# A cross-and-deep recommendation kernel: a constant summed on VectorE, transposes moved later, squares moved earlier

## What was changed

- The sums of `w2 @ be1` over the eight blocks of a row are made by VectorE (eight operations on 128x512 fp32 values), and TensorE only sums over the partitions, with four fp32 matmuls by a column of ones at step 110. This and the pass over `w2` that finds row maxima move from tile 2 to tile 1.
- Of the transposes of the next tile, group 2 goes from step 141 to 145, group 3 from 145 to 148, and group 4 from 149 to step 2 of the next tile. ScalarE's eighth result of a tile is now taken ahead of the next tile's last group.
- Between tile 0 and tile 1 ScalarE sums tile 1's squares ahead of taking tile 0's results; the last four of those come after two groups of tile 1.
- VectorE's `scale_w2` comes three `y_block`s later in one tile.

```diff
+        shift_tmp = spread[:, 1, :, :].rearrange("p i r -> p (i r)")[:, 0:L2]
...
-        SHIFT2_AT = {60: 0, 70: 1, 80: 2, 90: 3}
-        TURN_AT = {112: 0, 114: 1, 141: 2, 145: 3, 149: 4}
+        SHIFT2_AT = 110
+        TURN_AT, TURN_OWN = {112: 0, 114: 1, 145: 2, 148: 3}, {2: 4}
...
-            relu_h1(0, range(M1))
             sum_squares(1)
-            for g in range(GROUPS):
+            relu_h1(0, range(TB))
+            for g in range(2):
+                upper(1, g)
+            relu_h1(0, range(TB, M1))
+            for g in range(2, GROUPS):
                 upper(1, g)
...
                     relu_h1(t, [6])
-                    for g in range(2, GROUPS):
+                    for g in range(2, GROUPS - 1):
                         upper(t + 1, g)
                     relu_h1(t, [7])
+                    upper(t + 1, GROUPS - 1)
...
                 v.tensor_reduce(part2[:, 0:1], gw1[:, :], AX.X, ALU.add, apply_absolute_value=True)
+                link(v.tensor_scalar(shift_tmp, w2_raw[:, 0, :], e1[:, 0:1], None, ALU.mult))
+                for k in range(1, M1):
+                    link(v.scalar_tensor_tensor(out=shift_tmp, in0=w2_raw[:, k, :], scalar=e1[:, k:k + 1], in1=shift_tmp,
+                                                op0=ALU.mult, op1=ALU.add))
+                dve.sem_inc(s_w2e, 1)
+
+            def second_bounds():
                 dve.wait_ge(s_shift2, 1)
...
+                    if t == 1:
+                        second_weights()
...
-                    if t == 2:
-                        second_weights()
                 h1_statistics(t, range(5))
+                if t == 1:
+                    second_bounds()
...
-                if t == 2 and n in SHIFT2_AT:
-                    m = SHIFT2_AT[n]
-                    pe.wait_ge(s_w2, 16)
-                    last = shift(side[:, SH2:SH2 + M2], w2_raw, e1, M1, [m])
-                    if m == M2 - 1:
-                        last.then_inc(s_shift2, 1)
+                if t == 1 and n == SHIFT2_AT:
+                    pe.wait_ge(s_w2e, 1)
+                    for m in range(M2):
+                        last = mm(side[:, SH2 + m:SH2 + m + 1], shift_tmp[:, m * PT:(m + 1) * PT], ones[:, 0:1],
+                                  start=True, stop=True)
+                    last.then_inc(s_shift2, 1)
...
+                if t > 1 and n in TURN_OWN:
+                    turn(t, TURN_OWN[n])
```

More of the change, by code:

```diff
@@ L247, in wide_cross_mlp @@
         s_h1in = [sem(f"s_h1in{j}") for j in range(N2)]
-        s_shift2, s_shift2r = sem("s_shift2"), sem("s_shift2r")
+        s_w2e, s_shift2, s_shift2r = sem("s_w2e"), sem("s_shift2"), sem("s_shift2r")
         s_2ask, s_2sum, s_h2s = sem("s_2ask"), sem("s_2sum"), sem("s_h2s")
@@ L928, in _ @@
                     lower_h(t - 1)
+                    for g in range(2, 5):
+                        y_block(c, g)
                     if t == SEEN1 + 2:
                         scale_w2()
-                    for g in range(2, 5):
-                        y_block(c, g)
-                    if t == 2:
-                        second_weights()
                 h1_statistics(t, range(5))
+                if t == 1:
+                    second_bounds()
                 tile_scale(t + 1)
@@ L1224, in dots @@
                     pe.wait_ge(s_rownum, t // 2)
-                if g == 0 and t == 3:
+                if g == 0 and t == 2:
                     pe.wait_ge(s_shift2r, 1)
```

## The program it belongs to

```python
emb = emb_tables[jnp.arange(NT)[None, :], categorical_input]          # 2048 x 26 x 90
x = jnp.concatenate([emb.reshape(2048, -1), numerical_input], axis=1) # 2048 x 2353
h = _bn(jax.nn.relu(x @ w1.T + b1), g1, be1)                          # 2353 -> 1024
h = _bn(jax.nn.relu(h @ w2.T + b2), g2, be2)                          # 1024 -> 512
h = h @ w3.T + b3                                                     # 512 -> 256
xc = x
for i in range(3):
    s = xc @ cross_alphas[i]
    xc = xc * s[:, None] + cross_bias[i] + xc
z = _bn(jnp.concatenate([xc, h], axis=1), bn_g, bn_b)
return jax.nn.sigmoid(z @ wf.T + bf)
```

## The kernel as it stood

| what | us |
|---|---|
| time, median of 3 runs (lowest to highest) | 717.0 (715.86 to 717.18) |
| profiled execution, its own time | 716.58 |
| profiled execution, span | 714.6 |
| TensorE (PE) matmul busy | 636.3 (89%) |
| VectorE (DVE) busy | 478.2 (67%) |
| ScalarE (ACT) busy | 316.0 (44%) |
| GpSimd (POOL) busy | 440.6 (62%) |
| the 416 gathers on GpSimd: busy, and idle ahead of them | 394.3, and 131.6, of which 126.2 "issue" |

### Profiler output for the unedited kernel

The page is one execution under the profiler, slowest core; times in us unless marked ns, Lnnn a source line. Parts: engine busy times, 40 slices in busy tenths (PEclk is TensorE's granted clock), DMA queues, the critical chain, the costliest instruction groups (busy, mean ns, idle before and its releaser), DMA issues.

```text
span 714.6 us, 21747 instructions
## 1 busy us (share of the span) xinstructions
PE 636.3 (89%) x9484; PEld 572.2 (80%) x9484; DVE 478.2 (67%) x1375; ACT 316.0 (44%) x510; POOL 440.6 (62%) x453
## 2 busy tenths in 40 slices
PE   0059699997999999999999999999999999899993
PEld 0049599997999999999999999999999965454453
DVE  5879244757484865858496666749475889888764
ACT  0076455233534643463455245435533445333463
POOL 5777777777777777777777777777730002114174
PEclk9999889999999999999999999999999999999995
DMA  8963545544553535355445454545320476348500
GB/s 308 405 148 38 106 68 106 100 76 65 110 134 42 136 39 137 39 136 108 69 69 107 71 109 69 123 54 139 39 54 3 149 291 258 139 146 309 217 12 1
DMA packets 25631, 84.52 MB, mean 118 GB/s; under 512 B 9904, under 2 KB 10304, under 8 KB 21184
## 3 DMA queue, kind: packets, MB, share of 16 engines
q0 software_dynamic: 13312, 19.20, 24.6%
q1 hardware_dynamic: 12224, 63.94, 23.0%
HBM read 57.68 MB, written 25.42 MB: 116 GB/s over the span
## 4 chain that ended last, share of the span: by engine, by line
PE 75%; DVE 11%; POOL 6%; ACT 4%; issue 3%; DMA 1%; SPq 0%; DVEq 0%; POOLq 0%
PE acc L1179 18%; PE acc L1181 18%; PE acc L1180 18%; PE tp L1210 5%; PE yb L1255 4%; POOL nat L413 3%; DVE xT_sb L757 2%; POOL arena L440 2%; ACT xT_sb L467 2%; PE tp L1179 2%; PE tp L1180 2%; PE tp L1181 2%; PE side L1186 1%; PE tiny L1176 1%; PE side L1218 1%
## 5 line engine op out<-in xcount | busy, mean ns | idle before, releaser
L413 POOL DMA_INDIRECT nat<-table,index x416 | 394.3, 948 | 131.6 <-issue 126.2
L1179 PE MATMUL acc<-xT_sb,arena 128*128 128x128 f16 x2304 | 405.8, 220 | 3.3 <-DVE xT_sb L757 3.3
L1180 PE MATMUL acc<-xT_sb,arena 128*128 128x128 f16 x2304 | 405.8, 220 | 0.0
L1181 PE MATMUL acc<-xT_sb,arena 128*128 128x128 f16 x2304 | 405.8, 220 | 0.0
L1179 PEld LDWEIGHTS acc<-xT_sb,arena 128*128 128x128 f16 x2304 | 228.5, 99 | 4.1 <-DVE arena L765 4.1
L1180 PEld LDWEIGHTS acc<-xT_sb,arena 128*128 128x128 f16 x2304 | 226.9, 98 | 1.5
L1181 PEld LDWEIGHTS acc<-xT_sb,arena 128*128 128x128 f16 x2304 | 226.8, 98 | 0.0
L479 ACT ACTIVATE arena<-acc,vec_sb,iv_h 128x128 f32<-128x128 f32 x128 | 57.7, 458 | 182.6 <-PE acc L1267 179.9
L827 DVE SCALAR_TENSOR_TENSOR yb<-spread,vec_sb,yb 128x256 f32<-128x256 f32 x304 | 126.8, 482 | 7.1 <-PE yb L1255 5.5
L421 POOL TENSOR_TENSOR arena<-arena 128x512 f16<-128x512 f32 x16 | 24.4, 1527 | 129.2 <-ACT arena L614 129.2
L467 ACT ACTIVATE xT_sb<-tp,sc_x 128x512 f16<-128x512 f32 (+1 forms) x77 | 49.6, 665 | 84.0 <-DVEq L750 59.5
(11 more groups left out here) (284 smaller groups left out, 892.4 us busy)
## 6 DMA issues: line engine op xcount, KB each, us to landing
x_spill<-nat SPq DMA_DIRECT2D x10, 1176.5 KB, 5.8
arena<-w1t SPq DMA_DIRECT2D x4, 2048.0 KB, 17.7
h_spill<-arena SPq DMA_DIRECT2D x16, 512.0 KB, 3.5
nat<-table,index POOLq DMA_INDIRECT x416
arena<-h_spill SPq DMA_DIRECT2D x3, 2048.0 KB, 8.2
xt_spill<-xT_sb SPq DMA_DIRECT2D x4, 1216.0 KB, 5.6
nat<-xt_spill SPq DMA_DIRECT2D x4, 1216.0 KB, 6.5
w_raw<-x_spill SPq DMA_DIRECT2D x4, 1176.5 KB, 5.7
```

Of the source, the lines that this page charges most:

```text
L413: nc.gpsimd.indirect_dma_start(nat[:, s, f * E:(f + 1) * E], None, table_rows, bass.IndirectOffsetOnAxis(ap=index[:, t, f:f + 1], axis=0), ...
L1179: mm(out, w(0), x(0), start=first, stop=False)
L1180: mm(out, w(0), x(1), start=False, stop=False)
L1181: return mm(out, w(1), x(0), start=False, stop=last)
```

## Measured

Faster: a run takes 0.76% less time than it did.

The changed kernel took 710.76 us (median of 10 runs, 709.51 to 711.2) against 716.12 us for the kernel before in 10 runs that include its first three (712.57 to 717.59). The ratio is 0.9924, with a 95% interval of 0.991 to 0.9939: 5.4 us less. The profiled execution took 710.64 us with a span of 708.7 us, 5.9 us less than before, at a mean granted TensorE clock of 0.973 (before 0.974).

A forecast was written before the change was run, and what follows sets the result against it. TensorE was taken to set the first layer's pace, with GpSimd's gathers close behind and capping the gain at 6 to 7.5 us; with one 0.8 us wait removed later, 717.0 - 7.4 gave 709.6 us, range 707.0 to 713.0.

The forecast's parts named there:

- more time would be freed than the gathers let through: First layer: about 15 us of TensorE time freed, but tile 15's transposes come only 6 to 7.5 us earlier.
- The later transposes: First layer: moving transposes later removes most of 7.5 us of TensorE waits for VectorE, 0.3 to 0.8 us a tile.
- The pieces of that sum: TensorE's freed 15 us: tile 2's four 1.73 us sums (6.9 us), the squares wait, VectorE waits, less new costs.
- the wait of 3.0 us for the squares: Between tiles 0 and 1 TensorE waits until 82.56 us; squares made earlier give back about 3 us.
- The forecast microsecond of delay at step 110: Tile 1: VectorE's new work, some 11 us, fits its idle time but may delay step 110 by a microsecond.
- The four sums over partitions: On TensorE, replacing tile 2's four sums: a quarter of one old piece each by the count, about 0.9 us together.
- the rest of the freed time would turn into waits for gathers: Last tiles of the first layer: freed time beyond 6 to 7.5 us becomes gather waits, about a microsecond each tile.
- The gathers do not move: GpSimd, first layer: 416 gathers keep their pace of 0.94 + 0.31 us, the last issued at 526.26 us.
- The lag between the last gather's issue and its use: End of tile 15's gathers: issued at 526.26 us, the last should land between 528.5 and 530 us; tile 0 showed 3.7 us.
- one wait of 0.8 us for VectorE would still go behind that point: After tile 15's first transposes: one further TensorE wait of 0.8 us is removed.
- the later layers would move along: Layers after the first: they shift earlier with it, for a sum of 717.0 - 7.4 us.
- The granted clock did not fall for the new waits: Slower case: TensorE waits over 1 us every tile, its clock falls to half, about 721 us; chance of slower 0.04.

## Looking back

### Why the prediction was right, and where its size was off

The prediction was 709.6 us (707.0 to 713.0); the time was 710.76. The main cause of the measured gain, and of its limit, is the pace of the gathers: GpSimd issues 416 of them one after the other, at the same pace before and after the change (one every 1.25 us). The change freed enough on TensorE to run into them, and from then on the first layer ended when they did. With 20 of the 416 gathers left out the changed kernel took 700.7 us instead of about 711, while the kernel before, with the same 20 left out, took 717.0 us against 716.6. So these gathers cost nothing measurable before, and about 10 us after. Two profiled executions of the changed kernel began tile 1's transposes 2.9 us apart (79.72 and 76.83 us) and tile 15's 0.1 us apart (530.56 and 530.67 us): a lead of TensorE is given back at the gathers.

- That more time would be freed than the gathers let through: right. About 15 us were forecast as freed. With the 20 gathers left out, the time from tile 1's first transposes to tile 15's fell from 457.65 to 444.67 us, by 13.0 us, with a wait of 1.8 us for one early gather still in it, which makes 14.8. That this comes so near to 15 is in part luck. 2.2 us of it were gained in tile 10, which the forecast gave no term. The later transposes, forecast to remove most of 7.5 us of waits for VectorE, gave less: the ten tiles 4 to 9 and 11 to 14 held 5.4 us of these waits and became 3.4 us shorter.
- The pieces of that sum, in the changed kernel with all gathers: tile 2, from its own first transposes to tile 3's, fell from 38.67 to 31.12 us, 7.6 us, for the matmuls taken out (6.9 us), a wait of 0.3 us for VectorE, and a rest that is not accounted for. Between the tiles 0 and 1 the wait of 3.0 us for the squares went: from tile 1's first transposes to VectorE's first use of tile 0's total (94.60 before, 92.36 after) it took 12.64 us instead of 16.07. The forecast microsecond of delay at step 110 came as 0.92 us of waiting. The four sums over partitions there were forecast at 0.9 us and took 1.05; the forecast calls each of them a quarter of one old piece, but by the matmuls counted it is an eighth (2 of 16), and its 0.9 us are right for that.
- The 2.2 us in tile 10 (33.52 us before, 31.32 with the 20 gathers left out) go with the move of VectorE's `scale_w2` behind three blocks of the cross layers. Timelines of VectorE and TensorE before, then of VectorE after:

```profile
399.03 0.16 DVE L692 TENSOR_SCALAR bound<-tiny 128x1 f32<-128x1 f32 x1 [1.86 <-PE tiny L1176]
402.48 0.66 PE L1255 MATMUL yb<-const_sb,nat 128*128 128x128 f32 x4 [1.46 <-DVE y_stats L831]
```

```profile
395.28 0.14 DVE L699 TENSOR_SCALAR bound<-tiny 128x1 f32<-128x1 f32 x1
```

VectorE waited 1.86 us for a total from TensorE with the three blocks behind it, and TensorE then 1.46 us for the blocks; with the blocks ahead both waits are gone. The sum alone, and the transposes and squares alone, leave this move out, and both still show the wait of 1.46 us. No run made the move by itself.

- That the rest of the freed time would turn into waits for gathers of about a microsecond in each of the last tiles: right, six waits of 5.8 us in all. Either half of the change alone gains nearly the whole: the sum alone 4.3 us, transposes and squares alone 6.1 us, both 5.4 us.
- "The gathers do not move": this step failed, by a small size. VectorE's sum has both inputs in SBUF, and three gathers under it took 1.08 to 1.27 us instead of 0.94. All later gathers slid, the last from 526.26 to 527.14 us. With the running sum of VectorE's additions kept in PSUM no gather there took over 0.94 us. The lag between the last gather's issue and its use, taken as 2.2 to 3.7 us, of which only 3.7 had been read from a row, was 3.4. So tile 15's first transposes came 5.62 us earlier, not the forecast 6 to 7.5. With the transposes and squares alone, where the last gather was issued at 526.24 us, they came 6.3 us earlier.
- That one wait of 0.8 us for VectorE would still go behind that point: overstated. At ScalarE's third result of tile 15 the gain beyond those 5.62 us is 0.62 us (21.86 us from the first transposes before, 21.24 after), but at the fourth it is 0.33 (25.21 and 24.88). The chain that ended last shows where the rest was lost, in the changed kernel (start us, us, what):

```profile
552.05 1.57 DVE yb L834 x4
553.63 0.68 DVE y_stats L838 x2
554.35 0.44 PE yb L1271 x2
```

TensorE's cross-layer transposes there now wait for VectorE, which has become the later of the two: the first of them starts 0.30 us after the matmul ahead of it, where the matmuls around it start 0.06 us apart. 5.62 + 0.33 = 5.95 us, and the spans differ by 5.9.

- That the later layers would move along: right, as the difference of the spans is that of tile 15. The granted clock did not fall for the new waits: it was 1.00 from 455 to 475 and from 485 to 505 us, with a wait of 0.7 to 0.8 us in each.

The time came nearer to the forecast than the gain did, and that is luck: the forecast gain was 7.4 us and the measured one 5.4, but the forecast started from 717.0 us, the median of three runs, and over ten runs the kernel before took 716.12. The base was 0.9 us too high and hid as much of the miss.

### What to carry to other kernels

Where a free-running engine feeds the one that bounds the kernel, note by how much each of its deliveries comes ahead of its use, tile by tile: that slack, not the time freed, is the most that a faster consumer can gain there while the feeder keeps its pace. A wait of zero in the profile says nothing about it; here, with 3.4 us from a gather's issue to its use, the slack before the change was some 14 us in tile 4 and 6.5 us in tile 15, as over the last five tiles a tile took TensorE 31.9 us and the gathers 32.5. And once one part of a change has used up the slack, the other parts can only be measured with the feeder made shorter.

### What the runs showed of the hardware

An indirect gather issued by GpSimd took 0.94 to 0.96 us nearly always, beside a VectorE reduction of 4.41 us over SBUF too. In the eight profiles together 41 gathers, the first of each run aside, took 1.00 to 1.96 us. All 41 lay beside a `scalar_tensor_tensor` with both tensor inputs in SBUF: the sum in tile 1, or the operations of 1.28 us on 128x1024 fp32 near 40 to 56 us, which are in both kernels. With one of the sum's inputs in PSUM the gathers beside it took 0.94 us again. Either way its seven additions took 0.78 us each: there only GpSimd paid.

How much a gather lost depended on when it began. Each of the 41 took, to within 0.01 us, 0.94 us and what the VectorE operation still had to run 0.12 us after the gather's start; these operations had then been running for 0.26 us or more. Where the operation had been running for 0.21 us or less at that moment, the gather took 0.94 to 0.96 us, even when it lay wholly under such operations. The 0.12 us are fitted to these rows. An example from the kernel before, from the timelines of VectorE and GpSimd:

```profile
40.00 1.29 DVE L765 SCALAR_TENSOR_TENSOR arena<-arena,sc_w 128x1024 f16<-128x1024 f32 x1 [1.34 <-ACT arena L523]
40.23 1.88 POOL L413 DMA_INDIRECT nat<-table,index  x1 [0.30 <-issue]
```

At 40.35 us the operation had 0.94 us to go, and 0.94 + 0.94 is 1.88.

The Trainium skill, in "SBUF — State Buffer", section "Who interferes with whom", says that a VectorE instruction with two SBUF inputs contends with a GpSimd instruction that reads SBUF, that one with at most one SBUF input outside the two-port modes does not, and that a reduction never does. All three agree with the durations here. The Trainium skill also says, in "SBUF — State Buffer", section "SBUF: two separate sides", that whichever of the two starts first has the shared ports for its whole instruction and the other is blocked fully. The 41 slowed gathers agree, as each lost just the time that the operation still had to run; no run here shows which part of a gather was blocked.
